# The place of a small per-tile operation in VectorE's order, in the last stage of a graph network with experts

### What does this kernel compute?

```python
xn = _layernorm(x)
x = x + gnn(xn, edge_index, ...) + mix(xn, ...)
# ffn of y_in = _layernorm(x):
y = y_in + moe                    # two experts of 16 per row, weighted by softmax
mu, var = mean(y), var(y)
x = x + (y - mu) / sqrt(var + EPS) * gamma + beta
```

### What was edited?

In VectorE's loop the operation that makes the shift of tile t-1 moves behind the moments of tile t and the gamma of tile t-2. Its operands, its wait and its semaphore stay.

```diff
                     if t < TILES:
                         dve.wait_ge(acc_set, t + 1)
                         nc.vector.scalar_tensor_tensor(out=a, ...).then_inc(summed, 1)
-                    if 0 <= u < TILES:
-                        dve.wait_ge(rstd_ready, u + 1)
-                        nc.vector.scalar_tensor_tensor(out=shift[:, u % 4:u % 4 + 1], in0=old[:, 0:1], scalar=-1.0, in1=old[:, 1:2], op0=ALU.mult, op1=ALU.mult).then_inc(moments, 1)
                     if t < TILES:
                         dve.wait_ge(summed, t + 1)
                         stats = chain.issue(nc.vector.bn_stats(st[:, t % 2, :], a))
                     if v >= 0:
                         dve.wait_ge(normed, v + 1)
                         nc.vector.tensor_tensor(b, b, gamma[:], ALU.mult).then_inc(scaled, 1)
+                    if 0 <= u < TILES:
+                        dve.wait_ge(rstd_ready, u + 1)
+                        nc.vector.scalar_tensor_tensor(out=shift[:, u % 4:u % 4 + 1], in0=old[:, 0:1], scalar=-1.0, in1=old[:, 1:2], op0=ALU.mult, op1=ALU.mult).then_inc(moments, 1)
                     if t < TILES:
                         chain.wait(stats)
                         chain.wait(chain.issue(nc.vector.bn_aggr(m, st[:, t % 2, :])))
```

### What does the profiler show before the change?

One profiled execution on the slowest core, in us unless ns is written; L12 is line 12 of the kernel. 1 busy time (PEld: TensorE's weight loads), 2 busy tenths in 40 slices (PEclk: granted clock), 3 DMA queues, 4 the chain that ended last, 5 costly groups with the idle time before them and its releaser, 6 DMA issues. The chain is left out here.

```text
span 4208.2 us, 67541 instructions
## 1 busy us (share of the span) xinstructions
PE 3424.2 (81%) x14979; PEld 2537.9 (60%) x14980; DVE 2484.4 (59%) x6458; ACT 1072.9 (25%) x2364; POOL 483.4 (11%) x512
## 2 busy tenths in 40 slices
PE   1878627776666689999989999999999993899950
PEld 0555414444333268888878888878888883566630
DVE  7997779999987587777751111132333333455547
ACT  0431103478999900000000000000000000222223
POOL 1530010000000000000000000001111112442225
PEclk6996559999999799999999999999999996999975
DMA  3000001245555477777767777767777776333334
GB/s 92 1 1 30 31 20 74 108 184 224 239 243 242 181 241 242 245 240 242 240 215 246 245 244 244 245 218 262 259 259 262 257 251 215 108 96 97 95 95 140
DMA packets 225860, 754.76 MB, mean 179 GB/s; under 512 B 27616, under 2 KB 104055, under 8 KB 224207
## 3 DMA queue, kind: packets, MB, share of 16 engines
q1 hardware_dynamic: 177492, 558.61, 40.9%
q10 hardware_dynamic: 36396, 163.77, 9.6%
q0 software_dynamic: 11856, 31.03, 2.0%
HBM read 552.44 MB, written 200.85 MB: 179 GB/s over the span
## 5 line engine op out<-in xcount | busy, mean ns | idle before, releaser
L1133 PE MATMUL psum<-counts_slot,h_hi 128*128 128x512 f32 x3456 | 1112.8, 403 | 36.2 <-DMA counts_slot<-counts 36.2
L1133 PE MATMUL psum<-counts_slot,h_lo 128*128 128x512 f32 x3456 | 1071.1, 391 | 0.0
L943 PE MATMUL psum<-hot_col,hot_lane 128*128 128x512 bf16 x2208 | 585.4, 402 | 248.8 <-DVE hot_col L918 155.2
L1133 PEld LDWEIGHTS psum<-counts_slot,h_lo 128*128 128x128 f32 x3456 | 650.9, 188 | 139.9
L1133 PEld LDWEIGHTS psum<-counts_slot,h_hi 128*128 128x128 f32 x3456 | 637.3, 189 | 159.5 <-issue 38.5
L943 PEld LDWEIGHTS psum<-hot_col,hot_lane 128*128 128x128 bf16 x2208 | 308.1, 145 | 526.3 <-issue 455.2
L918 DVE TENSOR_SCALAR hot_col<-iota_h,step_cols 128x512 bf16<-128x512 f16 x2208 | 607.6, 363 | 0.0
L1407 DVE TENSOR_TENSOR z<-psum,bn_rows 128x256 f32<-128x256 f32 x147 | 62.4, 425 | 835.2 <-PE psum L1161 833.9
L1392 DVE TENSOR_TENSOR bn_rows<-bn_rows,counts_slot 128x512 f32<-128x512 f32 (+1 forms) x612 | 404.2, 660 | 50.6 <-DVE bn_rows L1392 36.4
L968 ACT COPY bucket_tiles<-psum 128x512 f32<-128x512 f32 (+1 forms) x637 | 360.4, 566 | 194.0 <-POOLq L954 174.3
L971 ACT COPY psum<-zeros 128x512 f32<-128x512 f32 x636 | 382.7, 602 | 0.1
(11 more groups left out here) (322 smaller groups left out, 3700.7 us busy)
## 6 DMA issues: line engine op xcount, KB each, us to landing
counts_slot<-counts SPq DMA_DIRECT2D x576, 768.0 KB, 4.1
counts<-bucket_tiles ACTq DMA_DIRECT2D x180, 768.0 KB, 3.3
w<-in_L_ffn_w SPq DMA_DIRECT2D x32, 512.0 KB, 8.7
slot_x<-slot_rows SPq DMA_DIRECT2D x113, 129.0 KB, 2.3
row_plus_b<-in_L_ffn_b SPq DMA_DIRECT2D x113, 128.0 KB, 3.0
counts<-bucket_tiles ACTq DMA_DIRECT2D x12, 1024.0 KB, 3.9
token_rows<-token_out SPq DMA_DIRECT2D x48, 256.0 KB, 2.7
counts_slot_last<-counts SPq DMA_DIRECT2D x36, 256.0 KB, 2.7
```

What stands on the lines that cost most here:

```text
L943: nc.tensor.matmul(mem.psum[:, bass.ds(bank, CHUNK)], hot_lane[:, j, :, i], hot_col[:, j, i, :], start=False, stop=False, skip_group_check ...
L1133: last = nc.tensor.matmul(sums_of[parity(n)][a][:, :], form(rows[:, s, a * P:(a + 1) * P]), form(cells), start=start, stop=stop)
```

### What were the times without the change?

| what | value |
|---|---|
| median of three runs | 4202.85 us (4201.68 to 4204.21) |
| the profiled execution: its time, its span | 4209.95 us, 4208.2 us |
| last stage, VectorE: sum L1900, mean of one | 475 ns |
| last stage, VectorE: shift L1903 | 641 ns |
| last stage, VectorE: moments L1906 | 415 ns |
| last stage, VectorE: gamma L1909 | 405 ns |
| last stage, VectorE: aggregate L1912, eps L1913 | 169 ns, 153 ns |
| last stage, GpSimd: power L871, residual L1869 | 716 ns, 726 ns |
| last stage, ScalarE: gate L1877, normalise L1883 | 493 ns, 600 ns |

### What was expected?

The VectorE-GpSimd ring was taken to bound the last stage, some 120 us of 4208. Saving 0.32 to 0.43 us on 46 tiles (15 to 20 us), plus 1 us on the first three, gave 4184.5 us, range 4176 to 4191.

### Did it help?

Change in run time: -0.40%.

The changed kernel takes 4185.33 us (median of five, 4182.34 to 4190.26) against 4202.85 us before (median of five, 4198.10 to 4204.21): ratio 0.9960, 95% interval 0.9946 to 0.9973, 17.5 us less. The profiled execution took 4190.26 us with a span of 4188.5 us.

What follows compares the result with a forecast made beforehand.

Steps and rivals of the forecast that it cites:

- a ring through two engines: Last stage: eps, GpSimd's power, VectorE's shift, moments, gamma, aggregate and eps again set the round of 2.45 us a tile.
- The power hides behind the sum and the moments: Last stage: GpSimd's power runs behind VectorE's sum and moments (0.475 and 0.415 us), so the 0.44 us wait goes.
- The exclusion stays: Last stage: VectorE's shift and GpSimd's addition into res exclude each other, costing 0.51 us a tile; this remains, now with gamma.
- gamma first: Last stage: gamma ends at 1.33 us after eps, the addition lasts 0.97 to 1.89, shift ends with it; round 2.02.
- the addition first: Last stage: the addition precedes gamma, which ends near 1.9 us after eps; the shift follows at 2.0; round 2.13 us.
- The case beyond both: Last stage: the shift also goes ahead of the addition, bounded by GpSimd's own work near 1.85 us a round; kernel 4176 us.
- The feared case: Last stage: gamma and shift each held 0.51 us in one round; round 2.56, 0.11 more on 46 tiles, kernel 4208 us.
- The likelier round: Last stage: the round of about 2.02 us a tile, forecast for gamma going ahead of GpSimd's addition.
- the first three rounds: Start of the last stage: the first three tiles, which have no addition, save 1 us more.

### Why was the prediction right?

**The main cause.** The round of the last stage was a ring through two engines: VectorE added eps, GpSimd raised the variance to its power, and VectorE stood idle for 0.44 us before the shift. Behind the moments and gamma the shift comes when the power is done: that idle time, 21.8 us over 49 tiles, is 0 in the trace after, and the round went from 2.45 to 2.05 us. It fell by a little less than 0.44, as the moments, which now come right behind the sum, wait some 0.035 us a tile for its end (1.7 us over 49). Over the 45 rounds that had an addition in both traces this is 45 x 0.39 = 17.6 us, and with the first three rounds 18.9 us in the stage; the median fell by 17.5 us, to 4185.33.

That it is the wait, and not the meeting of shift and addition, is shown by a shift with one tensor input, which takes 0.21 us beside the addition in either place. In the old place, with the wait of 0.44 us, that kernel took 4187.36 us; in the new place, without it, 4165.14. With the two-input shift behind the moments alone, ahead of gamma, the shift was held to 0.67 us just as before the change, and the kernel still took only 4189.56 us, against 4204.08 for the kernel before on the same chip.

**The power hides behind the sum and the moments.** The prediction had VectorE do the next tile's sum and moments while GpSimd raises to the power. This held: with the shift right behind the moments the idle time ahead of it was gone but for 0.7 us at the last tile, which has no moments to put there, and the round was 2.12 us. The sum and the moments only just suffice: the shift started 0.03 us after the end of the power. Gamma, which doesn't need the power, gave the last 0.07 us.

**The exclusion stays.** The prediction said that GpSimd's addition and VectorE's two-input operations take turns, and that this costs the shift 0.5 us a tile and stays. It held: the shift takes 0.68 us in the round after against 0.15 before the first addition, and ends with the addition (4132.30 and 4132.28). The run with one input is the proof that the hold hangs on the form of the operation: 0.21 us in the same place, and 0.21 before the first addition. In the round the hold is worth less than 0.5 us: with the one-input shift in the old place the round fell from 2.45 to 2.05 us, as that form itself is 0.06 us slower than the two-input one and gamma then met the end of the addition (0.47 us for 0.40). The moments, also with one tensor input, ran beside an addition in 0.42 us. The Trainium skill, "SBUF — State Buffer", section "Who interferes with whom", says that a VectorE instruction with two SBUF inputs contends with a GpSimd instruction that reads SBUF, and one with at most one such input, outside the two-port modes, doesn't. The traces agree, with 0.68 against 0.21 us.

**Who goes first.** The prediction left two cases open, gamma first with a round of 2.02 us, or the addition first with 2.13. Gamma went first: both start at 4131.29, gamma takes 0.41 us, the addition 0.99. That the forecast of 4184.5 us came within 0.8 us of the median is partly luck: it lay midway between the two cases, the one that came would have given about 4182 (0.43 us on 46 tiles and 1 us off 4202.85), and the five runs spread over 8 us. The case beyond both, in which the shift too is ahead of the addition and the kernel comes to 4176 us, did not come: the two-input shift is held until the addition ends. Its bound was also wrong: GpSimd's own work was put near 1.85 us a round, and in the two runs in which GpSimd set the pace (the shift made a tile later, and the one-input shift in the new place) the round was 1.65 us.

**The feared case.** A round of 2.56 us, with gamma and shift both held by 0.51 us, did not come: gamma, starting with the addition, kept its 0.41 us, and only the shift was held, by the one addition of the round.

**Two more terms were a little off.** The likelier round was put at 2.02 us and measured 2.05. Gamma came as forecast, 0.92 us after eps against 0.93, and ended at 1.33; the addition took 0.99 us in place of 0.97, and the shift ended 0.02 us behind it. And the first three rounds, without an addition, were put at 1 us of gain in all and gave 1.26: from the first eps to the fourth they took 5.61 us before (4083.72 to 4089.33) and 4.35 after (4082.87 to 4087.22).

### What carries over to other kernels?

When an engine sends a small operation to another engine and waits for its answer, look at what it has to do that doesn't need the answer, and put that in between: here moving one operation took away an idle time of 0.44 us a tile, and the round became 0.39 us shorter. Read, in the same trace, what the moved operation will meet in its new place; a wait and a hold can sit on one operation and are cured apart, the wait by order (or by one tile more of lag), the hold by a form with a single tensor input. Each was worth about 0.40 us a round here. Once both are gone the next limit shows itself: GpSimd's own 1.65 us a tile.

### What was not expected of the hardware?

The same product of two columns as a `tensor_scalar`, with one factor as a per-partition scalar from the same SBUF tile, isn't held by the addition: 0.21 us against 0.68, and 0.21 us also where no addition runs. The second factor still comes from SBUF, but not as a second tensor.

GpSimd's power on one column seems to be stretched by a two-input operation of VectorE beside it: 0.72 us beside the sum, 0.55 us for the last tile, which has no sum, and 0.80 us for the last tile of the run with the shift made a tile later, where it started beside a gamma. No run took the sum away by itself.

In the trace an operation that has to wait its turn doesn't lose the whole of the other's time: the addition, started together with a gamma of 0.41 us, grew by 0.27 (0.72 to 0.99).
